# Taking single-row copies on SyncE out of the last two gather passes of a graph kernel

**Trace summary.** One profiled execution on the slowest core, in us unless ns is written; L12 is line 12 of the kernel. 1 busy time (PEld: TensorE's weight loads), 2 busy tenths in 40 slices (PEclk: granted clock), 3 DMA queues, 4 the chain that ended last, 5 costly groups with the idle time before them and its releaser, 6 DMA issues.

```text
span 13772.3 us, 49878 instructions
## 1 busy us (share of the span) xinstructions
PE 962.9 (7%) x3313; PEld 687.1 (5%) x3313; DVE 7205.8 (52%) x6973; ACT 5427.3 (39%) x6327; POOL 8519.6 (62%) x8602
## 2 busy tenths in 40 slices
PE   4122222220000000200000010000000000000001
PEld 3111111110000000100000010000000000000001
DVE  8644454446777775788888733433333222222222
ACT  5333333334555554566666523332322222222221
POOL 2466666667777776677777755665655555554554
PEclk7555555555555555555555555555555555555555
DMA  8645555545555554555555523333333222222222
GB/s 304 239 157 174 172 180 162 171 154 159 191 191 191 190 190 151 181 200 200 199 198 198 172 62 90 94 91 87 92 82 84 68 73 71 74 72 74 73 73 72
DMA packets 918375, 1946.12 MB, mean 141 GB/s; under 512 B 336921, under 2 KB 552693, under 8 KB 917620
## 3 DMA queue, kind: packets, MB, share of 16 engines
q1 hardware_dynamic: 586988, 1130.38, 23.7%
q0 software_dynamic: 330944, 812.65, 21.0%
q10 hardware_dynamic: 144, 0.41, 0.0%
HBM read 1203.79 MB, written 740.82 MB: 141 GB/s over the span
## 4 chain that ended last, share of the span: by engine, by line
issue 34%; SPq 26%; POOL 24%; ACT 4%; another core or an unknown queue 4%; DVE 4%; DMA 2%; PE 1%; POOLq 0%; ACTq 0%; DVEq 0%
POOL region L1419 23%; SPq L1745 21%; SPq L1749 3%; SPq L1712 1%; ACT psB L1621 1%; DMA region<-start_rows_by_src 1%; DVE region L692 1%; DVE region L693 1%; SPq L1721 0%; ACT work L1339 0%; ACT work L1608 0%; POOL start_rows_by_dst L1172 0%; PE psR L795 0%; ACT work L1684 0%
## 5 line engine op out<-in xcount | busy, mean ns | idle before, releaser
L1419 POOL DMA_INDIRECT region<-x,ix_s x1597 | 1510.5, 946 | 1410.8 <-DVEq L1511 906.1
L1608 ACT COPY work<-region 128x1664 f32<-128x1664 f32 (+1 forms) x496 | 1166.3, 2351 | 2959.8 <-issue 1320.0
L1419 POOL DMA_INDIRECT region<-h,ix_s x1597 | 1510.5, 946 | 1055.3 <-issue 541.3
L1590 DVE TENSOR_TENSOR_SCAN work<-work,psR 128x1792 f32<-128x1792 f32 (+2 forms) x496 | 1971.4, 3975 | 156.3 <-ACT work L1684 58.2
L1419 POOL DMA_INDIRECT region<-k,ix_s x1612 | 1524.8, 946 | 848.5 <-issue 534.8
L1419 POOL DMA_INDIRECT region<-kv,ix_s x1612 | 1711.5, 1062 | 518.8 <-issue 518.8
L1419 POOL DMA_INDIRECT region<-qm,ix_s x1612 | 1685.1, 1045 | 547.6 <-issue 547.6
L1490 DVE TENSOR_TENSOR_SCAN psB<-psB,work 128x1792 f32<-128x1792 f32 (+1 forms) x496 | 1485.2, 2994 | 401.1 <-ACT psB L1621 197.3
L1684 ACT COPY work<-work 128x1664 f32<-128x1664 f32 (+2 forms) x496 | 1537.3, 3099 | 0.0
L1575 DVE TENSOR_TENSOR psR<-region,psB 128x1664 f32<-128x1664 f32 x124 | 235.1, 1896 | 2084.7 <-ACT psR L1683 1282.1
L1683 ACT COPY psR<-work 128x128 f32<-128x128 f32 (+2 forms) x496 | 188.5, 380 | 2690.8 <-DMA state_p<-work 1934.5
(11 more groups left out here) (343 smaller groups left out, 5187.6 us busy)
## 6 DMA issues: line engine op xcount, KB each, us to landing
region<-start_rows_by_dst SPq DMA_DIRECT2D x248, 832.0 KB
state_p<-work SPq DMA_DIRECT2D x124, 936.0 KB
state_p<-work SPq DMA_DIRECT2D x124, 884.0 KB
region<-start_rows_by_src SPq DMA_DIRECT2D x124, 832.0 KB
start_rows_by_dst<-zero_t SPq DMA_DIRECT2D x62, 1664.0 KB
state_pA<-work SPq DMA_DIRECT2D x124, 832.0 KB
state_p<-work SPq DMA_DIRECT2D x124, 832.0 KB
start_rows_by_src<-zero_t SPq DMA_DIRECT2D x1, 59904.0 KB
```

The source lines that it names most:

```text
L1419: g_.indirect_dma_start(to[b][:, k, 0:wd_s], None, q.tabs, bass.IndirectOffsetOnAxis(ap=ix_s[b][:, k:k + 1], axis=0))\
L1590: c.do(nc.vector.tensor_tensor_scan(q.st[:, 0:F * (K + 1)], decay_at(q, b)[:, 0:F * (K + 1)], summed[:, 0:F * (K + 1)], 0.0, ALU.mult, ALU ...
L1608: nc.scalar.copy(f_by_t(q.zt, q.HF)[:, :, 1:K + 1].rearrange("p f t -> p t f"), rows_d[b][:, :, :].rearrange("p t w -> p (t w)")[:, 0:K * ...
```

**Starting point.**

- median of 3 runs (lowest, highest): 11373.36 us (11373.01, 11374.85)
- span of the profiled execution: 13772.3 us
- busy in it: GpSimd, VectorE, ScalarE, TensorE: 8519.6, 7205.8, 5427.3, 962.9 us
- gathers by indirect DMA in the five passes: 1612, 1612, 1612, 1597, 1597
- chain of waits, by line: GpSimd gather L1419: 23%
- SyncE row copy L1745, numbers' load L1749, store L1712: 21%, 3%, 1%
- DMA queues: hardware_dynamic (SyncE) / software_dynamic (GpSimd): 23.7% / 21.0% of 16 engines' span

**Reference program.**

```python
# layer 2 (attention over the edges of a destination)
h = jnp.einsum('ni,hio->nho', x, W)
e = e_src[src] + e_dst[dst]
e = jnp.where(e >= 0, e, NEG_SLOPE * e)
exp_e = jnp.exp(e - e_max[dst])
alpha = exp_e / (sum_exp[dst] + EPS)
out = jax.ops.segment_sum(alpha[..., None] * h[src], dst, num_segments=num_nodes)
# layer 3 (weighted sum)
agg = jax.ops.segment_sum(edge_weight[:, None] * x[row], col, num_segments=x.shape[0])
h = (agg + x) @ W1.T + b1 + agg * x @ W2.T + b2
out = jax.nn.leaky_relu(h, negative_slope=0.2)
```

**Change tried.** SyncE's copies, the column loads, VectorE's wait for them, and the transposing of the row numbers are taken out. GpSimd gathers all 13 columns of every half in P2 and P3, in the same loop as in the other passes.

```diff
             def gathers(self, b):
-                return K * (IT // 2) - (self.ahead.cols if self.ahead and b else 0)
+                return K * (IT // 2)
...
-            def pair(i, short):
+            def pair(i):
                 for b in range(2):
                     g_.wait_ge(*q.on(f"free{b}", i + 1))
...
-                    for k in range(K - (short and b)):
+                    for k in range(K):
                         g_.indirect_dma_start(to[b][:, k, 0:wd_s], None, q.tabs, ...)
...
-            if q.ahead:
-                pair(0, False)
-                pair(1, False)
-                n = q.ahead.pairs
-                with g_.Fori(0, q.ahead.cols) as j:
-                    for u in range(n):
-                        pair(j * n + (u + 2), u == n - 1)
-            else:
-                with g_.Fori(0, IT // 2) as i:
-                    pair(i, False)
+            with g_.Fori(0, IT // 2) as i:
+                pair(i)
...
                 v.wait_ge(*q.rows(b, gathered(q, i, b)))
-                if brought(q, i, b):
-                    v.wait_ge(S("column_in"), 16 * (column_number(q, columns_ahead(q, i) - 1) + 1))
...
-        def row_ahead(sp, q, j, r, number):
-            d, wd = q.tabs.shape[1], COPIED[q]
-            row = q.tabs.rearrange("n d -> (n d)")[bass.ds(number * d, wd)].rearrange("(a d) -> a d", a=1)
-            sp.dma_start(ahead_t[j, r:r + 1, 0:wd], row).then_inc(S(f"row_ahead{column_number(q, j) % 2}"), 16)
...
-        def column_in_sp(sp, q, j):
-            wd = q.tabs.shape[1]
-            c = column_number(q, j)
-            sp.wait_ge(S(f"row_ahead{c % 2}"), (c // 2 + 1) * 16 * P)
-            sp.wait_ge(*q.on("free1", q.ahead.first + j * q.ahead.pairs + 1))
-            sp.dma_start(gathered_rows(q)[1][:, K - 1, 0:wd], ahead_t[j, :, 0:wd]).then_inc(S("column_in"), 16)
...
                 for b in range(2):
                     if not last and q.near is not None:
                         sp.wait_ge(*q.on("made", i * 6 + (3 * b + 1)))
                         near_load(sp, q, i + 1, b)
-                    if brought(q, i, 1) and not b:
-                        column_in_sp(sp, q, columns_ahead(q, i) - 1)
-                    if fetch:
-                        mid = (a + z) // 2
-                        for r in (range(a, mid), range(mid, z))[b]:
-                            row_ahead(sp, q, j, r, numbers[r - a])
```

More of the change, by code:

```diff
@@ L165, in graph_layers_kernel @@
         head = sb("head", [P, D])
-        numbers_f = sb("numbers_f", [P, 27])
-        numbers_i = sb("numbers_i", [27, P], I32)
-        numbers_ps = psB[:, 3, 256:256 + P]
         bias2 = [sb(f"bias2_{o}", [P, P]) for o in range(2)]
@@ L300, in graph_layers_kernel @@
         psrow_src = [stat[:, :, :, :].rearrange("p j a h -> p (j a h)")[:, b * K * 12:(b + 1) * K * 12] for b in range(2)]
[L303 to L314, removed]
         keys_dram = dram("keys_in", [2, P, C])
@@ L327, in graph_layers_kernel @@
         x3_t = dram("x3", [NN * P + 1, D])
-        ahead_t = dram("rows_ahead", [OFTEN.cols, P, 288])
         keyrow_t = [dram(f"keyrow{o}", [P, T], I16) for o in range(2)]
@@ L389, in graph_layers_kernel @@
         passes = [PB, PA, P1, P2, P3]
-        AHEAD = {P2: OFTEN, P3: OFTEN}
-        COPIED = {P2: D + 16, P3: D}
         for q in passes:
-            q.ahead = AHEAD[q] if q in AHEAD else None
-        for q in passes:
-            q.ahead_before = sum(p.ahead.cols for p in passes[:passes.index(q)] if p.ahead)
             q.bv, q.abig, q.st, q.psrow, q.zt, q.prod = bv, abig, st, psrow, zt, prod
@@ L1417, in pair @@
                     g_.sem_inc(S("pool_go"), 1)
-                    for k in range(K - (short and b)):
+                    for k in range(K):
                         g_.indirect_dma_start(to[b][:, k, 0:wd_s], None, q.tabs, bass.IndirectOffsetOnAxis(ap=ix_s[b][:, k:k + 1], axis=0))\
                           .then_inc(q.rows(b, 0)[0], 16)
-            if q.ahead:
-                pair(0, False)
-                pair(1, False)
-                n = q.ahead.pairs
-                with g_.Fori(0, q.ahead.cols) as j:
-                    for u in range(n):
-                        pair(j * n + (u + 2), u == n - 1)
-            else:
-                with g_.Fori(0, IT // 2) as i:
-                    pair(i, False)
[L1433 to L1439, removed]
+            with g_.Fori(0, IT // 2) as i:
+                pair(i)
         def gathered(q, i, b):
-            return 16 * (K * (i + 1) - (columns_ahead(q, i) if q.ahead and b else 0))
+            return 16 * K * (i + 1)
         def heads(t, q):
@@ L1722, in near_load @@
                          q.near[0:EP, :].rearrange("(p t) w -> p (t w)", t=T)[:, bass.ds(i * (2 * K * q.HF) + b * K * q.HF, K * q.HF)]).then_inc(q.s(f"near_in{b}"), 16)
[L1724 to L1739, removed]
-        def row_ahead(sp, q, j, r, number):
-            d, wd = q.tabs.shape[1], COPIED[q]
-            row = q.tabs.rearrange("n d -> (n d)")[bass.ds(number * d, wd)].rearrange("(a d) -> a d", a=1)
-            sp.dma_start(ahead_t[j, r:r + 1, 0:wd], row).then_inc(S(f"row_ahead{column_number(q, j) % 2}"), 16)
-        def numbers_of(q, j, a, z):
-            return nc.values_load_multi_w_load_instructions(numbers_i[q.ahead.at + j:q.ahead.at + j + 1, a:z], engines=(mybir.EngineType.SP,), min_val=0, max_val=PADN,
-                                                            skip_runtime_bounds_check_because="a row number is the number of a node, at most PADN")[1]
-        def column_in_sp(sp, q, j):
-            wd = q.tabs.shape[1]
-            c = column_number(q, j)
-            sp.wait_ge(S(f"row_ahead{c % 2}"), (c // 2 + 1) * 16 * P)
-            sp.wait_ge(*q.on("free1", q.ahead.first + j * q.ahead.pairs + 1))
-            sp.dma_start(gathered_rows(q)[1][:, K - 1, 0:wd], ahead_t[j, :, 0:wd]).then_inc(S("column_in"), 16)
-        def part_of(q, i):
-            n = q.ahead.pairs
-            return P * (i % n) // n, P * (i % n + 1) // n
         def pass_sp(sp, q):
@@ L1775, in pass_sp @@
                     bias_load(sp, 0, b)
[L1777 to L1781, removed]
             def two(i, last):
@@ L1785, in two @@
                     zeros_chunk_sp(sp, i)
-                j = i // q.ahead.pairs if q.ahead else 0
-                fetch = q.ahead and j < q.ahead.cols
-                if fetch:
-                    a, z = part_of(q, i)
-                    numbers = numbers_of(q, j, a, z)
                 for b in range(2):
@@ L2313, in _ @@
             v.sem_inc(S("edges_ready"), 1)
-            numbers_dve(v)
             pass_dve(v, PA)
@@ L2344, in _ @@
             carry_act(act, PB)
-            numbers_act(act)
             pass_act(act, PA)
@@ L2371, in _ @@
             carry_pe(pe, PB)
-            numbers_pe(pe)
             carry_pe(pe, PA)
```

**Forecast.** GpSimd's gather issues were taken to bound both passes, with SyncE's copies hidden; 30 more gathers at 1.13 to 1.25 us, less a few microseconds given back, made about +34 us: 11407 us, range 11320 to 11422.

**Outcome.** About level: a run takes 0.32% more time than it did.

The kernel takes 11409.38 us after the change (median of 6 runs, 11406.12 to 11414.88) against 11373.92 us before (6 runs, 11371.89 to 11374.92): 35.5 us more, a ratio of 1.0032 with a 95% interval of 1.0022 to 1.0042. The slowing is small, 0.3%, but clear of the noise.

The account below looks back on a forecast made before the run.

Parts of the forecast that it names:

- waits such as 15.31 us: P2 and P3 in the profile before: GpSimd waits 15.31 us mid-pass for a freed buffer, SyncE seemingly slower; not carried to timed runs.
- copies costing GpSimd nothing: P2 and P3: removing 3840 row copies and 30 column loads gains nothing, as a gather issue is 947 ns either way.
- unprofiled execution is quicker everywhere: Whole kernel: at GpSimd's unimpeded pitch the profile's span is still 982 us above the median, so a gather's unprofiled pitch is 1.13 us.
- the rest of the gap: Profile span 13772 us less 1417 us for unimpeded P2 and P3 gives 12355 us, still 982 us above the median.
- The 1.38 us: Time per gather in passes where no copies run, set against 1.61 and 1.80 us in P2 and P3.
- The idea that recording SyncE's instructions for each row: P2 and P3: recording four SyncE instructions per row may be what stretches the copies in the profile.
- +34 us: P2 and P3: 15 more gathers each, 30 x 1.13 to 1.25 = 34 to 38 us; sum about +34 us.
- the few microseconds to be given back: P2 and P3: a late column or store now and then gives back a few microseconds once the copies are gone.
- 10 us in a pair: SyncE in P2 and P3: 32 rows take 19 us, a pair about 29 us, leaving SyncE 10 us spare.
- The way to the other side: SyncE's rows over 0.9 us outlast a pair's gathers by a microsecond or two in 120 pairs; about 11220 us; faster: 0.22.

**Why the prediction was right.**

The forecast was 11407 us, in a range of 11320 to 11422, with slower as the likeliest outcome; 11409 us was measured, 0.3% slower, with an interval that lies wholly on that side. The main cause of the outcome: GpSimd's issue of gathers, one per 1.25 us without a pause, bounds the last two passes, and the change gives it 30 more. With the 30 gathers left out and the row copies left out as well (those columns then hold rows of an earlier pair), the kernel took 11371.85 us, 37.5 us under the changed one, which is 30 x 1.25. With all gathers and all copies (into an unused tile) it took 11409.71 us, 0.3 us from the changed one. With copies in P2 alone, 15 gathers fewer, it took 11392.54 us, about half way.

**Who sets the pace.** The prediction set aside what the profile before seemed to show, SyncE's row copies holding GpSimd back by waits such as 15.31 us, because the same profile's span was 2399 us above the timed median. That was right: a second profile of the same kernel has a span of 11383.1 us and both passes at 1.25 us per gather, and GpSimd waits 0.3 us at each freed buffer. The prediction's support for copies costing GpSimd nothing, an issue of 947 ns with and without them, holds in that first profile for PB, P2 and P3, but P1, without copies too, has a median of 1087 ns there. The experiments bear the statement out, with 945 ns beside all copies against 944 in the changed kernel.

**How the gap was explained.** This step failed. The prediction had "unprofiled execution is quicker everywhere", and took a gather's pitch (the time from the start of one to the start of the next) outside the profile as 1.13 us, by spreading the rest of the gap over all gathers. The pitch is 1.25 us, also in timed runs (37.5 us for 30 gathers), and it is the one that the stretched profile itself showed in P2 and P3 wherever GpSimd wasn't held back (0.94 + 0.30). There was a slip on the way: 1612 gathers were put into passes that have 1597, which makes the rest of the gap 982 us instead of 944; the pitch stays 1.13. The 1.38 us given for passes without copies was read from two of them; the third, PB, has 1.47. The whole gap was a disturbance of one recording: it stretched even PB, where no copies run, from 2014 to 2372 us. The idea that recording SyncE's instructions for each row (three, not four) causes the stretch falls too, since three recordings with 3840 copies each have spans of 11383, 11422 and 12550 us, within 13 us of their kernels' medians (11373, 11410 and 12553). That the forecast hit to 2 us is partly luck: its +34 us rests on the wrong 1.13 us, and the error is small only because it counts for 30 gathers (3.5 us), while the few microseconds to be given back didn't show. The mechanism, GpSimd's pace times 30 issues with the copies hidden, was right.

**What SyncE had to spare.** This was mis-sized: the prediction had 10 us in a pair; the second profile shows 3.31 + 1.34 = 4.6 us in the pair looked at and 5.6 us on average in P3. It took a row as 492 + 2 x 37 + 29 = 595 ns, with two register operations; the trace has one, 3840 for the 3840 rows of both passes, so the records add up to 558 ns. It put nothing for reading 32 row numbers, which takes 3.4 us, nor for the two stores, 0.65 us. The rows themselves take more than their records, too: in the pair looked at they follow each other at 0.68 and 0.70 us. The rest is between the records. The Trainium skill, on the page "Perfetto Trace Analysis", section "Sequencer-only Instruction (DRAIN, etc)", says that the profiler reports only the execution and leaves out the semaphore wait and what follows it. That a queue's records add up to less than its time is what this trace shows, 0.56 against 0.68 us or more. The Trainium skill's page "DMA: Bandwidth & Descriptors", section "Latency and other measured facts", puts the floor of a `tensor_load` at about 600 ns. The loads here, of 32 numbers, took 3.43 us, well above that floor.

**The way to the other side.** The rival was a row cost above 0.9 us outside the profile, which would have made the change a gain of some 150 us. A row costs SyncE 0.69 us on average with no time to spare, in a recording whose span agrees with the timed runs. The mechanism is real, though: with 64 copies in a pair of P3 instead of 32, and as many gathers left out in all, the kernel took 12552.78 us, 1180 us more than before, and GpSimd waited for times such as 35.72 us. The arrangement that was taken out paid only because it stayed within SyncE's spare time.

**What was to be given back.** "A few microseconds" for late columns or stores didn't show: taking only SyncE's part out moved the time from 11372.94 to 11371.85 us, inside the uncertainty of about 10 us; a few microseconds could hide in it.

**What to carry to other kernels.**

When one engine issues without a pause, the price of a change is the number of its issues times their measured pitch, here 1.25 us with the 0.30 us between them, and work moved to an engine with time to spare is free only as far as that time goes: here 32 row copies in a pair cost nothing that could be measured, and 64 cost 1180 us, as GpSimd and VectorE then waited for SyncE. Take the pace of a queue from the start-to-start time of a run of its instructions, not from the sum of their durations, and check with the counts how many instructions one item has. When a profile's span is 21% above the timed median, test the profile on stretches that neither theory touches before reading any wait in it: PB alone, at 1.47 us per gather where one issue and its gap take 1.25, and with pauses such as 8.62 us that no row explained, could have told that the whole recording was off.

**What the runs showed of the hardware.**

3840 single-row copies on SyncE's queue, beside GpSimd's gathers, left the gather issue at 945 ns against 944, although their packets raise the total from 792042 to 919335. The medians with and without copies differ by 1.1 us with the 30 gathers left out and by 0.3 us with all gathers; the uncertainty is about 10 us. A register-addressed copy of one row took SyncE 0.69 us from start to start in the kernel that SyncE bounds, and a load of 32 row numbers into its registers 3.43 us. Two recordings of the same 49878 instructions had spans of 13772.3 and 11383.1 us; in the longer one, durations such as that of SyncE's register operations ran from 1 to 1584 ns where the other has 37 to 52. Why is open. Apart from that, three of the four recorded kernels with copies took 12 to 14 us longer in the recorded execution than their medians (11384.9 against 11372.94, 11406.39 against 11392.54, 11423.8 against 11409.71), and the fourth, bound by SyncE, didn't (12552.08 against 12552.78).
